# Linear attention: one loop iteration for each block replaced by unrolled code with tokens on partitions and the convolution as diagonal products

**Profile.** One profiled execution on the slowest core, in us unless ns is written; L12 is line 12 of the kernel. 1 busy time (PEld: TensorE's weight loads), 2 busy tenths in 40 slices (PEclk: granted clock), 3 DMA queues, 4 the chain that ended last, 5 costly groups with the idle time before them and its releaser, 6 DMA issues. The chain is left out here.

```text
span 1735.5 us, 35382 instructions
## 1 busy us (share of the span) xinstructions
PE 1419.8 (82%) x13764; PEld 1099.0 (63%) x13764; DVE 754.8 (43%) x1813; ACT 540.6 (31%) x1222; POOL 414.6 (24%) x502
## 2 busy tenths in 40 slices
PE   5887689999987499999807666658999998759996
PEld 2555456677765499999605555535776766549994
DVE  4555345555522422222345666644555652132224
ACT  2655134555531122222102111102555553112220
POOL 5665200000001344444351111120000000124443
PEclk8999779999995699999858888756999997659997
DMA  6000011111101499999410000001111110139993
GB/s 205 2 2 2 13 28 29 31 33 33 31 6 43 164 328 325 329 322 329 143 56 1 0 0 0 0 13 24 33 35 29 36 28 6 43 128 336 325 323 118
DMA packets 62474, 170.45 MB, mean 98 GB/s; under 512 B 18715, under 2 KB 43659, under 8 KB 48012
## 3 DMA queue, kind: packets, MB, share of 16 engines
q0 software_dynamic: 21120, 130.53, 21.1%
q1 hardware_dynamic: 41228, 38.14, 8.0%
HBM read 139.37 MB, written 12.85 MB: 88 GB/s over the span
## 5 line engine op out<-in xcount | busy, mean ns | idle before, releaser
L912 DVE TENSOR_REDUCE xa_mx<-xa_ps_s 112x2 f32<-112x750 f32 x256 | 241.0, 941 | 245.5 <-PE xa_ps_s L657 242.1
L663 PEld LDWEIGHTS xa_ps_p<-xa_qT,xa_kT 32*125 32x125 f32 x3072 | 197.0, 188 | 112.9 <-ACT xa_p L836 78.7
L663 PE MATMUL xa_ps_p<-xa_qT,xa_kT 32*125 32x112 f32 x3072 | 239.6, 287 | 31.9 <-DVE xa_mx L912 11.1
L836 ACT ACTIVATE xa_p<-xa_ps_p 125x672 f32<-125x672 f32 x256 | 187.0, 730 | 239.6 <-PE xa_ps_p L663 239.6
L657 PE MATMUL xa_ps_s<-xa_kT,xa_qT 32*112 32x375 f32 x1024 | 244.3, 555 | 11.5 <-DVE xa_mx L912 7.7
L1516 PEld LDWEIGHTS ex_ps_h<-ex_xT,ex_w 128*128 128x128 f32 x1792 | 213.3, 195 | 10.4 <-DMA ex_w<-in_experts0a,ex_now 3.9
L1516 PE MATMUL ex_ps_h<-ex_xT,ex_w 128*128 128x128 f32 x1792 | 213.9, 279 | 6.8 <-DMA ex_w<-in_experts0a,ex_now 3.5
L1527 PE MATMUL ex_ps_y<-ex_w,ex_hT 128*128 128x256 f32 x896 | 202.7, 379 | 0.0
L1527 PEld LDWEIGHTS ex_ps_y<-ex_w,ex_hT 128*128 128x128 f32 x896 | 165.9, 190 | 20.2
L1550 ACT ACTIVATE ex_hT<-ex_ps_h,ex_w 128x128 f32<-128x128 f32 x224 | 70.0, 363 | 274.9 <-PE ex_ps_h L1516 268.7
L1562 DVE TENSOR_SCALAR ex_hT<-ex_ps_h,ex_w 128x128 f32<-128x128 f32 x224 | 68.3, 347 | 173.3 <-PE ex_ps_h L1516 172.1
(11 more groups left out here) (271 smaller groups left out, 2224.2 us busy)
## 6 DMA issues: line engine op xcount, KB each, us to landing
xa_kT<-xa_kU SPq DMA_DIRECT2D x128, 93.8 KB
ys<-ex_y SPq DMA_DIRECT2D x56, 128.0 KB
xa_qT<-xa_qU SPq DMA_DIRECT2D x64, 56.0 KB
xn<-rt_xn SPq DMA_DIRECT2D x8, 448.0 KB
cT<-in_ctxT SPq DMA_DIRECT2D x4, 750.0 KB, 8.3
xa_qT<-xa_nmT SPq DMA_DIRECT2D x128, 1.8 KB
x<-in_x SPq DMA_DIRECT2D x4, 448.0 KB, 5.6
out_x<-x SPq DMA_DIRECT2D x16, 112.0 KB
```

The source lines that it names most:

```text
L663: return pe.matmul(bp[0:CT, i, c * S:(c + 1) * S], kT[r:r + 32, b % RB, n, c * CT:(c + 1) * CT], qT[r:r + 32, b % RB, n, :], start=True, s ...
L836: act.activation(p[slot % 4][:, :, :], bp[0:CT, :, 0:NC3 * S], ACT.Exp).then_inc(exped, 1)
L912: dve.tensor_reduce(mx[:, b % 2, j:j + 2, n], bsc[0:S, :, 0:CL], AX, ALU.max).then_inc(maxed, 1)
```

**Timings so far.**

- time, median of 3 runs: 1756.2 us (1736.65 to 1761.88)
- the profiled execution: 1737.61 us, span 1735.5 us
- TensorE matmul busy, whole span: 1419.8 us (82%)
- VectorE busy: 754.8 us (43%)
- ScalarE busy: 540.6 us (31%)
- GpSimd busy: 414.6 us (24%)
- between 880 and 1135 us: TensorE, VectorE, ScalarE, GpSimd busy: 152.32, 154.04, 44.28, 47.93 us of 255
- between 912.9 and 1105.5 us: granted TensorE clock: 0.84 of full speed

**Reference program.**

```python
x = x + L1_attn(layernorm(x))

def L1_attn(h):                      # 16 blocks of 112 tokens, 8 heads of 32
    q, k, v = h @ Wq.T, h @ Wk.T, h @ Wv.T
    gate = h @ Wg.T
    q = q * cos + rotate_half(q) * sin
    k = k * cos + rotate_half(k) * sin
    kv = einsum('bshd,bshe->bhde', k, v)
    num = einsum('bshd,bhde->bshe', q, kv) * 32 ** -0.5 + v.sum(axis=1)
    den = einsum('bshd,bhd->bsh', q, k.sum(axis=1)) * 32 ** -0.5 + 112
    conv = depthwise_conv(v, lepe_w, 5 taps over the tokens) + lepe_b
    return ((num / den[..., None] + conv) * gate) @ Wo.T
```

**Change tried.** The linear attention is written anew; nothing else changes. All 16 blocks are unrolled, with constant indices. Values and gates come from one product with the tokens on partitions, numerators and denominators too: the values carry four columns of ones for each half of the channels, so that the sums of the keys and the sums of the values come out of the same products. Values are transposed for the convolution, and the gated rows are transposed ahead of the output product. The convolution is, for each half of the channels, five products of shifted values with diagonal matrices of taps, and a sixth product that adds the bias; the twelve diagonal matrices are made once, by VectorE. Queries and keys, values, and normalised rows have two buffers, the gates three. The division moves from GpSimd to VectorE, and its reciprocals are 8 for each token in place of 256. The new sum is written into x at once and its statistics into their place, without the copies that the register indices had needed. Left out of the diff as shown here: the removed lines (they are in the kernel above) and the allocation of semaphores.

```diff
--- before.py
+++ after.py
@@ -993,224 +993,303 @@
 def linear_attention(nc, g):
...
     ph = Phase(nc, "lin")
     PAD = TAPS // 2
...
+    HM = MH // 2
+    VW = P + HM
+    xn = ph.sb("xn", [S, 2, D])
     xT = ph.sb("xT", [P, 2, S])
...
     t1 = ph.sb("t1", [S, 2 * D])
     t2 = ph.sb("t2", [S, 2 * D])
...
+    qk = ph.sb("qk", [S, 2, 2 * D])
+    v = ph.sb("v", [S, 2, 2, VW])
+    gate = ph.sb("gate", [S, 3, D])
     qT = ph.sb("qT", [P, 2, S])
...
+    vT = ph.sb("vT", [P, 2, S + 2 * PAD])
+    kv = ph.sb("kv", [P, 2, VW])
+    mask = ph.sb("mask", [P, 2, VW])
+    taps = ph.sb("taps", [P, 2, TAPS + 1, P])
+    inv = ph.sb("inv", [S, 2, HM])
+    o1 = ph.sb("o1", [S, D])
+    o3 = ph.sb("o3", [S, D])
+    og = ph.sb("og", [S, D])
     oT = ph.sb("oT", [P, 2, S])
...
+    stats = ph.sb("stats", [S, 6])
+    ba, bqk, bvg, bkv, bt, bnd, bc, bo = [ph.ps(n, [P, 512]) for n in ("a", "qk", "vg", "kv", "t", "nd", "c", "o")]
...
+    def on(b):
+        return 0 <= b < NB
+    def flat(ap):
         return ap.rearrange("p c t -> p (c t)")
+    num = bnd[0:S, 0:2 * VW].rearrange("t (m n) -> t m n", m=2)
     with nc.Block() as block:
         @block.tensor
         def _(pe):
...
+            def x_turn(b):
+                pe.wait_ge(x_normed, b + 1)
+                reused(pe, o_t, b - 2)
+                for c in range(2):
+                    last = pe.transpose(ba[:, c * S:(c + 1) * S], xn[:, b % 2, c * P:(c + 1) * P], g.ident[0:S, 0:S])
+                last.then_inc(x_turned, 1)
+            def queries_keys(b):
+                pe.wait_ge(x_t, b + 1)
+                reused(pe, roped, 3 * b)
+                for c in range(2):
+                    last = pe.matmul(bqk[0:S, :], xT[:, c, :], g.w_l1[:, c, 0:2, :].rearrange("p r n -> p (r n)"),
+                                     start=(c == 0), stop=(c == 1))
+                last.then_inc(qk_made, 1)
+            def values_gates(b):
+                reused(pe, v_copied, b)
+                reused(pe, g_copied, b)
+                for c in range(2):
+                    last = pe.matmul(bvg[0:S, :], xT[:, c, :], g.w_l1[:, c, 2:4, :].rearrange("p r n -> p (r n)"),
+                                     start=(c == 0), stop=(c == 1))
+                last.then_inc(vg_made, 1)
+            def keys_values(b):
+                pe.wait_ge(qk_done, b + 1)
+                pe.wait_ge(v_copied, b + 1)
+                if b == 0:
+                    pe.wait_ge(set_v, 2)
+                reused(pe, kv_masked, b)
+                for m in range(2):
+                    last = pe.matmul(bkv[:, m * VW:(m + 1) * VW], qk[:, b % 2, D + m * P:D + (m + 1) * P], v[:, b % 2, m, :],
+                                     start=True, stop=True)
+                last.then_inc(kv_made, 1)
+            def q_turn(b):
+                pe.wait_ge(vT_copied, b + 1)
+                for m in range(2):
+                    last = pe.transpose(bt[:, m * S:(m + 1) * S], qk[:, b % 2, m * P:(m + 1) * P], g.ident[0:S, 0:S])
+                last.then_inc(q_turned, 1)
+            def v_turn(b):
+                pe.wait_ge(v_copied, b + 1)
+                reused(pe, q_t, b)
+                for m in range(2):
+                    last = pe.transpose(bt[:, (2 + m) * S:(3 + m) * S], v[:, b % 2, m, 0:P], g.ident[0:S, 0:S])
+                last.then_inc(v_turned, 1)
+            def convolution(b):
+                pe.wait_ge(vT_copied, b + 1)
+                reused(pe, conv_added, b)
+                for m in range(2):
+                    for n in range(TAPS):
+                        last = pe.matmul(bc[0:S, m * P:(m + 1) * P], vT[:, m, n:n + S], taps[:, m, n, :],
+                                         start=(n == 0), stop=False)
+                    last = pe.matmul(bc[0:S, m * P:(m + 1) * P], g.ones[:, 0:S], taps[:, m, TAPS, :], start=False, stop=True)
+                last.then_inc(conv_made, 1)
+            def numerators(b):
+                pe.wait_ge(kv_masked, b + 1)
+                pe.wait_ge(q_t, b + 1)
+                reused(pe, divided, b)
+                pe.matmul(bnd[0:S, 0:2 * VW], g.ones[0:S, 0:S], v[:, b % 2].rearrange("t m n -> t (m n)"), start=True, stop=True)
+                for m in range(2):
+                    last = pe.matmul(bnd[0:S, m * VW:(m + 1) * VW], qT[:, m, :], kv[:, m, :], start=False, stop=True,
+                                     skip_group_check=True)
+                last.then_inc(num_made, 1)
+            def o_turn(b):
+                pe.wait_ge(gated, b + 1)
+                pe.wait_ge(x_t, min(b + 3, NB))
+                for c in range(2):
+                    last = pe.transpose(ba[:, (2 + c) * S:(3 + c) * S], og[:, c * P:(c + 1) * P], g.ident[0:S, 0:S])
+                last.then_inc(o_turned, 1)
+            def out_product(b):
+                pe.wait_ge(o_t, b + 1)
+                reused(pe, x_summed, b)
+                for c in range(2):
+                    last = pe.matmul(bo[0:S, 0:D], oT[:, c, :], g.wo_l1[:, c, :], start=(c == 0), stop=(c == 1))
+                last.then_inc(out_made, 1)
+            pe.wait_ge(taps_set, 2 * (TAPS + 1))
+            x_turn(0)
+            for t in range(NB + 2):
+                if on(t):
+                    queries_keys(t)
+                if on(t - 1):
+                    keys_values(t - 1)
+                    q_turn(t - 1)
+                if on(t):
+                    values_gates(t)
+                if on(t - 2):
+                    o_turn(t - 2)
+                if on(t - 1):
+                    convolution(t - 1)
+                    numerators(t - 1)
+                if on(t + 1):
+                    x_turn(t + 1)
+                if on(t):
+                    v_turn(t)
+                if on(t - 2):
+                    out_product(t - 2)
         @block.scalar
         def _(act):
...
+            def x_copy(b):
+                act.wait_ge(x_turned, b + 1)
+                reused(act, vg_made, b)
+                act.activation(flat(xT[:, :, :]), ba[:, 0:2 * S], ACT.Copy).then_inc(x_t, 1)
+            def q_copy(b):
+                act.wait_ge(q_turned, b + 1)
+                reused(act, num_made, b)
+                act.activation(flat(qT[:, :, :]), bt[:, 0:2 * S], ACT.Copy).then_inc(q_t, 1)
+            def v_copy(b):
+                act.wait_ge(vg_made, b + 1)
+                reused(act, num_made, b - 1)
+                act.activation(v[:, b % 2, :, 0:P], bvg[0:S, 0:D].rearrange("t (m e) -> t m e", m=2), ACT.Copy).then_inc(v_copied, 1)
+            def g_copy(b):
+                reused(act, gated, b - 2)
+                act.activation(gate[:, b % 3, :], bvg[0:S, D:2 * D], ACT.Copy).then_inc(g_copied, 1)
+            def vT_copy(b):
+                act.wait_ge(v_turned, b + 1)
+                reused(act, conv_made, b)
+                if b == 0:
+                    act.wait_ge(set_v, 2)
+                act.activation(vT[:, :, PAD:PAD + S], bt[:, 2 * S:4 * S].rearrange("p (m t) -> p m t", m=2), ACT.Copy) \
+                    .then_inc(vT_copied, 1)
+            def o_copy(b):
+                act.wait_ge(o_turned, b + 1)
+                reused(act, out_made, b)
+                act.activation(flat(oT[:, :, :]), ba[:, 2 * S:4 * S], ACT.Copy).then_inc(o_t, 1)
+            x_copy(0)
+            for t in range(NB + 2):
+                if on(t - 1):
+                    q_copy(t - 1)
+                if on(t):
+                    v_copy(t)
+                    g_copy(t)
+                if on(t - 2):
+                    o_copy(t - 2)
+                if on(t + 1):
+                    x_copy(t + 1)
+                if on(t):
+                    vT_copy(t)
         @block.vector
         def _(dve):
...
+            def halves(ap):
+                return ap.rearrange("t (h r e) -> t h r e", r=2, e=MD // 2)
+            def wide(ap, r):
+                return ap[:, r * MD // 2:(r + 1) * MD // 2].unsqueeze(1).to_broadcast([S, 2 * MH, MD // 2])
+            def normed_row(b):
+                if b % 4 == 0:
+                    dve.wait_ge(rstd, b // 2 + 2)
+                reused(dve, x_turned, b - 1)
+                layer_norm(dve, g, xn[:, b % 2, :], b).then_inc(x_normed, 1)
+            def rope(b):
+                dve.wait_ge(qk_made, b + 1)
+                reused(dve, qk_done, b)
+                dve.tensor_tensor(t1[:, :].rearrange("t (h e) -> t h e", e=MD), bqk[0:S, :].rearrange("t (h e) -> t h e", e=MD),
+                                  g.rope[:, 0, 0:MD].unsqueeze(1).to_broadcast([S, 2 * MH, MD]), ALU.mult).then_inc(roped, 1)
+                for r in range(2):
+                    dve.tensor_tensor(halves(t2[:, :])[:, :, r], halves(bqk[0:S, :])[:, :, 1 - r], wide(g.rope[:, 1, :], r),
+                                      ALU.mult).then_inc(roped, 1)
+            def mask_kv(b):
+                dve.wait_ge(kv_made, b + 1)
+                reused(dve, num_made, b)
+                if b == 0:
+                    dve.wait_ge(set_p, 3)
```

(169 more changed lines are left out.)

**Estimate beforehand.** An exchange between TensorE and VectorE was taken to bound linear attention; sixteen blocks at 9.8 us (157 us) plus some 16 us give about 173 us in place of 242, so 1687 us, between 1655 and 1715.

**After the run.** The kernel now needs 4.2% less time.

| | before | after |
|---|---|---|
| time, median | 1746.61 us (4 runs, 1736.65 to 1761.88) | 1680.47 us (4 runs, 1661.88 to 1687.72) |
| ratio, with 95% interval | | 0.9579 (0.9445 to 0.9712) |
| span of the profiled execution | 1735.5 us | 1660.1 us |
| linear attention stage, in those executions | 242.4 us | 169.6 us |
| the rest of the span | 1493.1 us | 1490.5 us |

What follows compares the result with a forecast made beforehand.

Steps and rivals of the forecast that it cites:

- no engine bounded the stage before, but an exchange between two of them: Linear attention, 14.1 us step: TensorE waits 4.83 us for normalised rows, VectorE 4.32 us for the output product.
- three things in the change take the exchange apart: Linear attention: rows normalised one block ahead, doubled buffers and later output product use remove the waits; stage 69 us less.
- TensorE then sets the pace at about 9.8 us a step: Linear attention blocks: TensorE's work sets the time, sixteen blocks at 9.8 us making 157 us.
- a sum of 10 us: TensorE's work for a block: convolution, projections, output, keys and values, numerators and transposes, about 10 us.
- The two 512-column projections: TensorE's two projections in each linear attention block, put at 4.1 us.
- the other terms: TensorE per block: output 1.0 us, keys and values 0.5, numerators 1.0, eight transposes 0.9.
- VectorE gets lighter, 4.9 us a step: VectorE in linear attention: ten convolution instructions and the wide reciprocal go, leaving 4.9 us a block, below TensorE's.
- filling, draining and making the diagonal matrices add 16 us to sixteen steps: Linear attention stage: filling, draining and twelve diagonal matrices add some 16 us to 157 us, about 173 us.
- at worst the queues still take turns at 14.1 us with the convolution on top: Linear attention rival: turns through rotation, gate, transposed output; convolution adds 43 us, about 1799 us; chance of slower 0.02.
- TensorE does nearly as much in a new step as in an old one: TensorE in linear attention: about 10 us a block, nearly what it does before, but without the wait.

**Why the prediction was right.**

It forecast 1687 us, in a range of 1655 to 1715; measured were 1680.47 us. The stage was to become 69 us shorter and became 72.8 us shorter. The main cause is the one that it named: in the old kernel TensorE and VectorE waited for each other in every step, and using the output product one step later ends that.

**That no engine bounded the stage before, but an exchange between two of them.** Right, and the main cause of the result. In a step of 14.1 us TensorE waited 4.83 us for the rows that VectorE normalises, and VectorE 4.32 us for the output product that TensorE makes last. Moving VectorE's addition of that product one step later, in the old kernel and with nothing else changed, took the stage from 242.4 to 178.2 us and the whole kernel to 1680.78 us, a ratio of 0.968 (0.9585 to 0.9776), where the full rewrite gave 0.9579 (0.9445 to 0.9712). That is 64.1 of the 72.8 us that the stage lost.

**That three things in the change take the exchange apart: rows normalised one block ahead, doubled buffers, and the later use of the output product.** Too wide. In the old kernel the third alone does it: that kernel already normalised the rows of block t+1 in step t, and it reached a step of 9.91 us with single buffers. What the doubled buffers give the new kernel no run shows.

**That TensorE then sets the pace at about 9.8 us a step, by a sum of 10 us.** Right but for one wait. The step is 9.97 us, and TensorE is busy 9.25 us of it. Leaving out ten convolution products took 2.18 us off the step, all of it in the part that is TensorE's work alone. The sum itself is loose: its terms add to 10.2 us, and the forecast reckons on with 9.8 without a reason. The two 512-column projections were put at 4.1 us, from a duration that held the end of a group; in the trace the first takes 1.71 us up to the next group and the second 1.88 us, 3.6 us in all. The convolution was put at 2.7 us and takes 2.62 us from its first record to the next group, and the other terms are each up to 0.14 us too large. A wait of 0.71 us in each step, for the gated rows, was put at nothing. These errors have opposite signs, so that the step came out so near is in part luck.

**That VectorE gets lighter, 4.9 us a step.** It is busy 5.18 us in one, 0.84 us of that because the gate takes 1.26 us in place of 0.42. But this was not where the gain came from: with the convolution left out of the old kernel its step stayed at 14.1 us, and VectorE only waited longer for the output product, 6.21 us in place of 4.32. The convolution went from an engine on which it had cost next to nothing to the one that now sets the pace, where its taps cost 36.0 us of the stage. It brought no shorter step: with the addition moved and the convolution left on VectorE, VectorE sets the pace, at 9.91 us.

**That filling, draining and making the diagonal matrices add 16 us to sixteen steps.** Too much. The stage was put at 173 us and took 169.6; 16 steps of 9.97 us leave 10.1 us for this. The first rows are normalised 2.4 us after the start in place of 7.7, and from the last normalisation to the end it is 25.3 us in place of 42.0. The 8.6 us by which the rewrite's stage is shorter than that of the old kernel with the addition moved lie at these ends: 5.3 us at the start and 8.1 us at the end, against 4.8 us that it takes longer between the first and the last normalisation.

**That at worst the queues still take turns at 14.1 us with the convolution on top.** This did not come about. What is left of it is the wait of 0.71 us: in each new step TensorE makes queries and keys, VectorE rotates them and only then gates the rows of an earlier block, and TensorE needs the gated rows before its next group. From the start of the queries and keys to the transpose of the gated rows it is 4.94 us, and TensorE has work in all but 0.71 us of it.

**That TensorE does nearly as much in a new step as in an old one.** By the busy time, yes, 9.25 us after and 9.29 before; but the prediction left out the clock. In the old kernel TensorE came out of its wait at a granted clock of 0.50 to 0.53, 1.2 GHz, for the first 3.5 us of a step that was read closely. With only the addition moved, the same instructions took 7.99 us in a step at 1.00. So the old work is 8.0 us at the upper clock and the new 9.3; the change adds 1.3 us a step on TensorE, and the wait that it takes away had cost the old kernel 1.3 us of lower clock beside itself. By these two steps the clock is the smaller part: 1.3 us of the 4.2 by which the step fell from 14.1 to 9.9 us in that run. No run changes the clock alone.

**What to carry to other kernels.**

When the busiest engine works about two thirds of a step, look in the timeline for a pair of waits that point at each other; here one engine's first instruction of a step waited for the other's last. Try first to consume that late result one step later: here three changed lines gave 64.1 of the 72.8 us that the rewrite of a whole stage gave. And before moving work to another engine, see whether it lies under a wait where it is, and what it will cost on the engine that sets the pace afterwards.

**What the runs showed of the hardware that was not expected.**

VectorE instructions that begin while GpSimd sums the two products of the rotation, both tiles in SBUF, end only after that sum. In the new kernel the gate, with two SBUF inputs, takes 0.42 us in the last two blocks, where GpSimd is idle, and 1.26 us as the median of all. One of the last two, in the timeline of that kernel:

```profile
1068.46 0.42 DVE L1236 TENSOR_TENSOR lin_og<-lin_o,lin_gate 112x256 f32<-112x256 f32 x1
```

In a step in the middle of the stage the gate begins at 1021.45 us, GpSimd's sum runs from 1021.17 to 1022.43 us, and the gate ends at 1022.71. It stands ahead of the transpose for which TensorE waits 0.71 us a step. The normalisation, one SBUF input and per-row scalars, takes 0.40 us in the new kernel, where it stands clear of that sum in nearly all blocks, and 0.98 us as the median in the old one, looped or unrolled, where it begins during the sum in 14 of 16 blocks: in the unrolled one from 1028.84 us, with the sum running from 1028.41 to 1029.68. The Trainium skill says this in "SBUF — State Buffer", section "Who interferes with whom": VectorE with two SBUF inputs, or in a mode that uses both ports, shares a pair of ports with GpSimd, and the later of the two is blocked until the first is done. The trace agrees for the gate, which ends 0.28 us behind the sum. The normalisation ends 0.14 us behind it in the same way, but in which mode it ran no run here shows. No run moved the sum away, so what that would give is open; an estimate from TensorE's one wait is at most 0.71 us a step.
